# Value projection for four heads at a time, packed bias columns, and a new order of steps in an attention and expert layer

## The chip, the cores and the metric

The kernel runs on one core of a Trainium2 chip. The metric is the device time of one execution in microseconds (us), as a median of several executions. The engines are TensorE (PE; its weight loads are PEld), VectorE (DVE), ScalarE (ACT), GpSimd (POOL) and SyncE (SP, which issues transfers).

## The reference

The layer adds an attention and a mixture of 32 experts (8 chosen per token) to its input. There are 2 batches of 1024 tokens of 128 channels, and 16 heads of 64. What matters here is the attention:

```python
xn = layernorm(x)
q, k = rmsnorm(xn @ Wq) * q_rms_w, rmsnorm(xn @ Wk) * k_rms_w    # per head
v = xn @ Wv
gate = softplus(einsum('bthd,hd->bht', k, u_n) / sqrt(D))
bias = -max(i - j, 0) * omega_eff[h] * gate[b, h, j]             # j <= i, else -inf
attn = softmax(q @ k.T / sqrt(D) + bias)
out = x + (attn @ v) @ Wproj + experts(xn)
```

## The kernel before

The work is cut into 16 stages, each for one pair of heads of one batch (and for two experts). A stage has 12 steps; in each, TensorE computes two blocks of transposed scores, ACT exponentiates them, and TensorE multiplies the block of the step before with the values. Between them stands the preparation of later pairs: the row maxima of the next pair (24 blocks of scores into the two banks SM, reduced on DVE), its bias rows and values, and the projection, norm and gate of the pair after that. All this preparation shares two PSUM banks, XB, in turn: the list PERIOD gives the order in which they are used, and a use waits until the use before it in the same bank has been read out. Each engine runs its instructions in the order written.

Of the kernel before, what the change touches and what calls it, by code (L numbers as in the profile page):

```python
# [72 lines left out]
PREP = ["k0", "k1", "q0", "q1", "nk0", "nk1", "nq0", "nq1", "gate"]  # L73
PERIOD = [("aug0", 1), ("aug1", 1), ("q0", 2), ("q1", 2), ("sum1", -1), ("mx", 0), ("v0", 1), ("pr0", -1), ("pr1", -1),
          ("nk0", 2), ("nk1", 2), ("mgu", 0), ("nq0", 2), ("nq1", 2), ("gate", 2), ("v1", 1), ("mrow", 1), ("meo", 0),
          ("sum0", 0), ("k0", 3), ("k1", 3)]
ORDER = [(_n, 0) for _n in PREP + ["aug0", "aug1"]] + [(_n, 1) for _n in PREP[:-1]]
ORDER += [("mrow", 0), ("v0", 0), ("v1", 0), ("gate", 1), ("k0", 2), ("k1", 2)]
for _s in range(NPAIR):
    ORDER += [(_n, _s + _d) for _n, _d in PERIOD if 0 <= _s + _d < NPAIR]  # L80
# [17 lines left out]
def layer(nc, x, w3, wproj, qw, kw, om, u, gwt, gup, dwn, cst, augq, out):  # L98
# [3 lines left out]
    with ctx:  # L102
# [35 lines left out]
        R = ACC[:, 3 * T:4 * T].rearrange("p (j r) -> p j r", r=P)  # L138
# [5 lines left out]
        vraw = sb("wv_raw", [P, P])  # L144
        vh, vl = sb("wv_hi", [P, P], r32), sb("wv_lo", [P, P], r32)
# [10 lines left out]
        V = [sb(f"v{i}", [P, TB, 2, D]) for i in range(2)]  # L156
# [6 lines left out]
        biased = sb("causal_scores", [P, 2, CH], bf16)  # L163
# [20 lines left out]
        def inside(host, *sizes):  # L184
# [46 lines left out]
            "bias_ready", "bias_rows_0", "bias_rows_1",  # L231
# [30 lines left out]
        def _(sp):  # L262
# [13 lines left out]
            def load_wv(p):  # L276

                if p < NPAIR:
                    wait(sp, S["wv_hi_ready"], p)
                    wait(sp, S["wv_lo_ready"], p)  # L280
                    sp.dma_start(vraw[:, :], w3[pair(p), :, 2 * P:3 * P]).then_inc(S["wv_in"], 16)
# [51 lines left out]
            for s in range(NPAIR):  # L333
                if s + 1 < NPAIR:
                    spread(s + 1)
                load_w(s + 3)
                load_experts(s)
                load_wv(s + 2)
# [18 lines left out]
        def _(pe):  # L357
# [45 lines left out]
            def gate(p):  # L403

                pe.wait_ge(S["qk_ready"], 4 * p + 2)
                pe.wait_ge(S["u2_ready"], p + 1)
                o = spare("gate", p)
                for j in range(TB):
                    last = mm(o[:, 2 * j:2 * j + 2], RAW[:, 1, j * P:(j + 1) * P], U2[:, :], start=True, stop=True)  # L409
                last.then_inc(S["spare_ready"], 1)  # L410

            def bias_rows(p):

                pe.wait_ge(S["bias_ready"], p + 1)
                for c in range(2):
                    o = spare(f"aug{c}", p)
                    for j in range(4):
                        last = nc.tensor.transpose(o[:, j * P:(j + 1) * P], R[:, 4 * c + j, :], ident)  # L418
                    last.then_inc(S["spare_ready"], 1)

            def max_chunk(p, g):
# [5 lines left out]
                if g == 0:  # L427
                    pe.wait_ge(S["bias_rows_0"], 2 * (p + 1))
                    pe.wait_ge(S["bias_rows_1"], 2 * (p + 1))
# [24 lines left out]
            def values_product(s, i):  # L454
# [3 lines left out]
                if i == 0:  # L458
                    pe.wait_ge(S["v_ready"], 2 * (s + 1))
# [3 lines left out]
                for a in range(2):  # L463
                    last = mm(AV[D * a:D * a + D, q0:q0 + w], V[b][:, jb, a, :], probs(s, i)[:, a, :],  # L464
# [11 lines left out]
            def moe_step(s, step):  # L476
# [7 lines left out]
                elif step == 6:  # L484
# [60 lines left out]
            gate(0)  # L545
# [16 lines left out]
            values(0, 0)  # L562
            values(0, 1)
            gate(1)
# [3 lines left out]
            for s in range(NPAIR):  # L568
                nxt, prep = s + 1 < NPAIR, s + 2 < NPAIR
                for i in range(NC):  # L570
# [39 lines left out]
                    if i == 9 and nxt:  # L610
                        values(s + 1, 1)
# [23 lines left out]
        def _(act):  # L635
# [15 lines left out]
            def split_values(p):  # L651

                act.wait_ge(S["wv_in"], 16 * (p + 1))
                if p > 0:
                    act.wait_ge(S["spare_ready"], use("v1", p - 1)[1])
# [144 lines left out]
            take_bias(0)  # L800
# [8 lines left out]
            max_row(0)  # L809
            round_off(1, 0)  # L810
            softplus(1)
# [6 lines left out]
            for s in range(NPAIR):  # L818
                nxt, prep = s + 1 < NPAIR, s + 2 < NPAIR
                for i in range(NC):  # L820
# [29 lines left out]
                    if i == 10 and prep:  # L850
                        split_values(s + 2)
# [10 lines left out]
        def _(dve):  # L862
# [7 lines left out]
            def diag(row0):  # L870

                return bass.AP(ACC[:, :].tensor, 3 * T + AUG + row0, [[4 * T, P], [P + 1, TB], [32, 2]])

            def gate_bias(p):
# [19 lines left out]
                Rv = R[:, :, AUG:AUG + 64].rearrange("p j (a r) -> p j a r", a=2)  # L894
                v.tensor_copy(Rv[:, :, :, 16].bitcast(r32), j3).then_inc(S["gs"], 1)
# [441 lines left out]
```

## Time and profile before

| | before |
|---|---|
| time, median of 3 (lowest to highest) | 846.06 us (841.22 to 849.31) |
| the profiled execution: its time, and its span | 849.96 us, 847.9 us |
| mean granted TensorE clock, as a share of full speed | 0.923 |
| PE busy, 3778 instructions | 776.9 us, 92% |
| PEld busy | 469.2 us, 55% |
| DVE busy, 1249 instructions | 458.6 us, 54% |
| ACT busy, 909 instructions | 452.2 us, 53% |
| POOL busy, 266 instructions | 397.4 us, 47% |
| value projection matmuls (L362, L363, L364 with 128 columns) | 384 |
| DVE copies of the values (L931) | 32, mean 687 ns |
| DVE copies of the bias rows (L922) | 32, mean 692 ns |
| one stage, from bias transposes to bias transposes on PE | 390.03 to 434.83, 44.8 us |

Busy time is the time in which an engine had an instruction running. Matmuls are pipelined, so one starts before the record of the one ahead of it ends: how fast they follow is read from the differences of their start times, not from the length of one.

### The profile page before, as it was taken

Reading aid. Unit: us, or ns where it says so; the run is one execution under the profiler, and the core shown is the slowest. Engines: PE = TensorE matmul, PEld = TensorE weight load, DVE = VectorE, ACT = ScalarE, POOL = GpSimd, SP = SyncE. Lnnn points to the kernel's source line nnn. Section 1 sums busy time; section 2 is a strip of 40 time slices with the busy share of each in tenths; the row PEclk is TensorE's granted clock in tenths of the full one; section 3 lists DMA queues with packets and bytes.
Section 4 is the critical chain, followed back from the end, with each engine's and each line's share of the span. In section 5 each row is a group of like instructions: output and inputs, shape, how many; then the busy total and the mean of one; then the engine's idle time right before and its main releaser. Section 6 shows DMA issues by size and latency. Waiting matters only on the chain.

```text
span 847.9 us, 11770 instructions
## 1 busy us (share of the span) xinstructions
PE 776.9 (92%) x3778; PEld 469.2 (55%) x3778; DVE 458.6 (54%) x1249; ACT 452.2 (53%) x909; POOL 397.4 (47%) x266
## 2 busy tenths in 40 slices
PE   2648899999999999999999999999999999999994
PEld 2434656566555656565565655556565656565541
DVE  6664565554637364553737364564747364656412
ACT  2323366555666555555665555565665556554450
POOL 1020247362645546362645546372646447273651
PEclk9856599989999898989999898999999799999996
DMA  5181531708052350707162350808071352617004
GB/s 147 32 194 20 118 73 20 171 1 178 13 130 60 72 119 12 178 1 159 32 132 59 66 125 7 183 1 179 12 154 38 76 114 48 137 21 161 18 6 106
DMA packets 42041, 71.60 MB, mean 84 GB/s; under 512 B 6747, under 2 KB 27995, under 8 KB 41980
## 3 DMA queue, kind: packets, MB, share of 16 engines
q1 hardware_dynamic: 35324, 66.00, 33.9%
q0 software_dynamic: 6144, 4.72, 3.4%
q8 instruction: 31, 0.51, 0.3%
q14 instruction: 30, 0.25, 0.1%
q10 hardware_dynamic: 512, 0.13, 0.1%
HBM read 14.17 MB, written 5.65 MB: 23 GB/s over the span
## 4 chain that ended last, share of the span: by engine, by line
PE 68%; DMA 9%; DVE 9%; SPq 9%; issue 2%; ACT 2%; POOL 0%; DVEq 0%; ACTq 0%; POOLq 0%
PE AV L464 15%; PE SM L431 10%; PE ST L446 8%; PE XB L401 7%; PE ST L447 6%; DMA w_raw<-in_w 6%; SPq L294 4%; PE XB L409 3%; PE XB L473 3%; PE XB L362 3%; SPq L299 3%; SPq L290 2%; PE XB L363 2%; PE XB L364 2%; PE XB L491 2%
## 5 line engine op out<-in xcount | busy, mean ns | idle before, releaser
L1240 POOL TENSOR_TENSOR prob_sums<-prob_sums,probs 128x1024 f32<-128x1024 f32 (+3 forms) x112 | 212.4, 1897 | 150.2 <-ACT probs L758 132.5
L431 PE MATMUL SM<-KM,QM 96*128 96x512 f32 (+3 forms) x384 | 167.5, 442 | 16.9 <-DVE row_max_halves L947 9.7
L758 ACT ACTIVATE probs<-ST 128x512 f32<-128x512 f32 (+3 forms) x320 | 133.1, 461 | 87.7 <-PE ST L452 56.7
L944 DVE CUSTOM_DVE_ANT_0 causal_scores<-SM,causal_of_max 128x128 bf16<-128x128 f32 (+3 forms) x256 | 123.8, 489 | 103.1 <-PE SM L431 95.1
L446 PE MATMUL ST<-cross 128*128 128x512 f32 (+3 forms) x384 | 143.2, 380 | 6.2 <-ACT prob_sums L758 4.5
L464 PE MATMUL AV<-probs,v 128*64 128x512 f32 (+3 forms) x640 | 143.0, 527 | 0.5 <-ACT probs L758 0.5
L431 PEld LDWEIGHTS SM<-KM,QM 96*128 96x128 f32 x384 | 73.2, 192 | 114.3 <-issue 43.3
L447 PE MATMUL ST<-QM,KM 97*128 97x512 f32 (+3 forms) x384 | 133.7, 355 | 0.0
L947 DVE TENSOR_REDUCE row_max_halves<-SM 128x1 f32<-128x512 f32 x128 | 88.3, 690 | 40.0 <-PE SM L431 39.5
L446 PEld LDWEIGHTS ST<-cross 128*128 128x128 f32 x384 | 75.2, 196 | 51.7 <-issue 23.5
L1226 POOL DMA_INDIRECT residual_and_experts<-expert_rows,slot_token_pair x32 | 51.9, 1622 | 80.7 <-DMA residual_and_experts<-expert_rows,slot_token_pair 78.2
L1206 POOL TENSOR_TENSOR qk_lo<-qk,qk_hi 128x1024 f32<-128x1024 f32 x32 | 75.8, 2370 | 28.7 <-ACT qk_hi L688 28.7
L447 PEld LDWEIGHTS ST<-QM,KM 97*128 97x128 f32 x384 | 75.6, 197 | 7.1 <-issue 0.2
L401 PE MATMUL XB<-qk_sq,consts 128*128 128x512 f32 x128 | 65.3, 635 | 9.5 <-DVEq L915 8.3
L678 ACT ACTIVATE qk_sq<-XB,eps 128x512 f32<-128x512 f32 x64 | 43.5, 680 | 53.4 <-PE XB L401 53.3
L665 ACT ACTIVATE qk<-XB 128x512 f32<-128x512 f32 x64 | 38.3, 598 | 36.5 <-PE XB L364 33.2
L1214 POOL COPY slot_token_pair<-slot_token 128x2 uint32<-128x2 uint32 x16 | 3.1, 197 | 105.2 <-DMA residual_and_experts<-expert_rows,slot_token_pair 99.4
L912 DVE SCALAR_TENSOR_TENSOR qk<-qk,qk_norm_weights,XB 128x512 f32<-128x512 f32 x64 | 47.6, 744 | 8.2 <-ACT XB L680 3.7
L922 DVE CAST KM<-XB 32x512 fp32r<-32x512 f32 x32 | 22.2, 692 | 49.1 <-PE XB L418 48.5
L978 DVE TENSOR_TENSOR prob_sums<-prob_sums,probs 128x768 f32<-128x768 f32 (+2 forms) x48 | 33.1, 690 | 26.7 <-ACT probs L758 19.2
L464 PEld LDWEIGHTS AV<-probs,v 128*64 128x64 f32 x640 | 32.7, 139 | 24.0 <-issue 14.2
L931 DVE COPY v<-XB 128x512 f32<-128x512 f32 x32 | 22.0, 687 | 42.5 <-PE XB L364 42.5
(137 smaller groups left out, 1218.5 us busy)
## 6 DMA issues: line engine op xcount, KB each, us to landing
cross<-qk_hi SPq DMA_DIRECT2D x64, 256.0 KB
cross<-qk_lo SPq DMA_DIRECT2D x64, 256.0 KB, 6.7
KM<-qk_hi SPq DMA_DIRECT2D x32, 256.0 KB, 3.8
QM<-qk_hi SPq DMA_DIRECT2D x32, 256.0 KB, 4.6
w_gate_up<-in_gup SPq DMA_DIRECT2D x16, 192.0 KB, 6.2
w_raw<-in_w SPq DMA_DIRECT2D x16, 128.0 KB, 7.3
w_down<-in_dwn SPq DMA_DIRECT2D x16, 96.0 KB, 6.7
token_table<-attn_out_T SPq DMA_DIRECT2D x1, 1280.0 KB, 5.7
```

What stands on the lines that cost most here:

```text
L401: mm(o, blk_ones, SQ[:, t, c * CH:(c + 1) * CH], start=True, stop=True).then_inc(S["spare_ready"], 1)
L431: mm(SM[:, g % 2, 0:w], QM[b][0:MROW, a, ib * P:(ib + 1) * P], KM[b][0:MROW, a, j0:j0 + w], start=True, stop=True).then_inc(S["max_scores" ...
L446: mm(o, KX[b][:, a, keys], QX[b][:, a, q0:q0 + w], start=True, stop=False)
L447: last = mm(o, KM[b][0:MROW + 1, a, keys], QM[b][0:MROW + 1, a, q0:q0 + w], start=False, stop=not diag)
L464: last = mm(AV[D * a:D * a + D, q0:q0 + w], V[b][:, jb, a, :], probs(s, i)[:, a, :], start=(jb == 0), stop=(jb == 4 * c + 3))
L758: fn(probs(s, i)[:, a, :], ST[:, a, 0:w], ACT.Exp).then_inc(S["probs_ready"], 1)
L912: v.scalar_tensor_tensor(half, half, qwk[:, 2 - t:3 - t], XB[:, bank, :], op0=ALU.mult, op1=ALU.mult).then_inc(S["qk_ready"], 1)
L944: v.tensor_tensor_reduce(biased[:, g % 2, 0:w], SM[:, g % 2, 0:w], causal[:, CH - w:CH], 1.0, NEG, ALU.add, ALU.max, o).then_inc(S["max_ta ...
L947: v.tensor_reduce(o, SM[:, g % 2, 0:w], axis=AX.X, op=ALU.max).then_inc(S["max_taken"], 1)
L1206: g_.tensor_tensor(LO[:, t, :], RAW[:, t, :], HI[:, t, :].bitcast(f32), ALU.subtract).then_inc(S[("lo_q_ready", "lo_k_ready")[t]], 1)
L1226: g_.indirect_dma_start(out=total, out_offset=bass.IndirectOffsetOnAxis(ap=idxc[s % 2][:, e:e + 1], axis=0), in_=YW[:, e, :], in_offset=No ...
L1240: g_.tensor_tensor(sums, sums, probs(s, i), ALU.add).then_inc(S["sums_added"], 1)
```

## The change

The values are now projected for the two pairs of heads 2m and 2m+1 together, with 256 columns to a matmul, over two stages: 12 matmuls in each of stages 0 to 13, and 24 before the first stage. The bias columns of two token blocks stand side by side in one 128 x 128 tile, so that four transposes make what eight made; their rows are all copied by DVE (four copies), where ACT copied half before. The masked scores of the row maxima are written back into their PSUM bank instead of an SBUF tile. The gate's eight matmuls are issued in groups of three, three and two over steps 7 and 8, the softplus and the read-out that follow come in step 9, and several other pieces move by a step. PERIOD has 20 uses of the two banks a stage in place of 21.

```diff
--- before.py
+++ after.py
-PREP = ["k0", "k1", "q0", "q1", "nk0", "nk1", "nq0", "nq1", "gate"]
-PERIOD = [("aug0", 1), ("aug1", 1), ("q0", 2), ("q1", 2), ("sum1", -1), ("mx", 0), ("v0", 1), ("pr0", -1), ("pr1", -1),
-          ("nk0", 2), ("nk1", 2), ("mgu", 0), ("nq0", 2), ("nq1", 2), ("gate", 2), ("v1", 1), ("mrow", 1), ("meo", 0),
-          ("sum0", 0), ("k0", 3), ("k1", 3)]
-ORDER = [(_n, 0) for _n in PREP + ["aug0", "aug1"]] + [(_n, 1) for _n in PREP[:-1]]
-ORDER += [("mrow", 0), ("v0", 0), ("v1", 0), ("gate", 1), ("k0", 2), ("k1", 2)]
+PREP = ["k0", "k1", "q0", "q1", "nk0", "nk1", "nq0", "nq1"]
+PERIOD = [("aug", 1), ("sum1", -1), ("q0", 2), ("q1", 2), ("mx", 0), ("pr0", -1), ("pr1", -1), ("va", 0), ("nk0", 2),
+          ("nk1", 2), ("mgu", 0), ("nq0", 2), ("nq1", 2), ("gate", 2), ("vb", 0), ("mrow", 1), ("meo", 0), ("sum0", 0),
+          ("k0", 3), ("k1", 3)]
+USES = {"va": NPAIR - 2, "vb": NPAIR - 2}
+ORDER = [(_n, 0) for _n in PREP + ["gate", "aug"]] + [(_n, 1) for _n in PREP]
+ORDER += [("mrow", 0), ("gate", 1), ("va", -2), ("vb", -2), ("va", -1), ("vb", -1), ("k0", 2), ("k1", 2)]
 for _s in range(NPAIR):
-    ORDER += [(_n, _s + _d) for _n, _d in PERIOD if 0 <= _s + _d < NPAIR]
+    ORDER += [(_n, _s + _d) for _n, _d in PERIOD if 0 <= _s + _d < USES.get(_n, NPAIR)]
...
         acc = ACC[:, 0:N]
-        R = ACC[:, 3 * T:4 * T].rearrange("p (j r) -> p j r", r=P)
+        RT = sb("bias_columns", [P, TB * 64])
+        R = RT[:, :].rearrange("p (j r) -> p j r", r=P)
+        R4 = RT[:, :].rearrange("p (t a r) -> p t a r", a=2, r=32)
         xh, xl = sb("xn_hi", [P, N], r32), sb("xn_lo", [P, N], r32)
...
-        vraw = sb("wv_raw", [P, P])
-        vh, vl = sb("wv_hi", [P, P], r32), sb("wv_lo", [P, P], r32)
+        vraw = sb("wv_raw", [P, 2 * P])
+        vh, vl = sb("wv_hi", [P, 2 * P], r32), sb("wv_lo", [P, 2 * P], r32)
...
-        V = [sb(f"v{i}", [P, TB, 2, D]) for i in range(2)]
+        V = [m.rearrange("p (k t a d) -> p k t a d", k=2, a=2, d=D)
+             for m in (sb("values", [P, 2 * T])[:, :], ACC[:, 2 * T:4 * T])]
...
-        biased = sb("causal_scores", [P, 2, CH], bf16)
...
-            def load_wv(p):
-
-                if p < NPAIR:
-                    wait(sp, S["wv_hi_ready"], p)
-                    wait(sp, S["wv_lo_ready"], p)
-                    sp.dma_start(vraw[:, :], w3[pair(p), :, 2 * P:3 * P]).then_inc(S["wv_in"], 16)
+            def load_wv(m):
+
+                if 2 * m < NPAIR:
+                    wait(sp, S["wv_hi_ready"], m)
+                    wait(sp, S["wv_lo_ready"], m)
+                    for k in range(2):
+                        sp.dma_start(vraw[:, k * P:(k + 1) * P], w3[pair(2 * m + k), :, 2 * P:3 * P]
+                                     ).then_inc(S["wv_in"], 16)
 
             def spread(p):
...
-            def values(p, c):
-
-                if c == 0:
-                    pe.wait_ge(S["wv_hi_ready"], p + 1)
-                    pe.wait_ge(S["wv_lo_ready"], p + 1)
-                o = spare(f"v{c}", p)
-                for j in range(4):
-                    at = batch(p) * T + c * CH + j * P
-                    last = mm3(o[:, j * P:(j + 1) * P], xh[:, at:at + P], xl[:, at:at + P], vh[:, :], vl[:, :])
+            def values(s, h):
+
+                m = s // 2 + 1
+                if s % 2 == 0 and h == 0:
+                    pe.wait_ge(S["wv_hi_ready"], m + 1)
+                    pe.wait_ge(S["wv_lo_ready"], m + 1)
+                o = spare(("va", "vb")[h], s)
+                for j in range(2):
+                    at = batch(2 * m) * T + (4 * (s % 2) + 2 * h + j) * P
+                    last = mm3(o[:, 2 * j * P:2 * (j + 1) * P], xh[:, at:at + P], xl[:, at:at + P], vh[:, :], vl[:, :])
                 last.then_inc(S["spare_ready"], 1)
...
 
-            def gate(p):
-
-                pe.wait_ge(S["qk_ready"], 4 * p + 2)
-                pe.wait_ge(S["u2_ready"], p + 1)
-                o = spare("gate", p)
-                for j in range(TB):
+            def gate(p, blocks):
+
+                if blocks[0] == 0:
+                    pe.wait_ge(S["qk_ready"], 4 * p + 2)
+                    pe.wait_ge(S["u2_ready"], p + 1)
+                    spare("gate", p)
+                o = XB[:, use("gate", p)[0], :]
+                for j in blocks:
                     last = mm(o[:, 2 * j:2 * j + 2], RAW[:, 1, j * P:(j + 1) * P], U2[:, :], start=True, stop=True)
+                if blocks[-1] == TB - 1:
+                    last.then_inc(S["spare_ready"], 1)
+
+            def bias_rows(p):
+
+                pe.wait_ge(S["bias_ready"], p + 1)
+                o = spare("aug", p)
+                for j in range(TB // 2):
+                    last = nc.tensor.transpose(o[:, j * P:(j + 1) * P], R[:, j, :], ident)
                 last.then_inc(S["spare_ready"], 1)
-
-            def bias_rows(p):
-
-                pe.wait_ge(S["bias_ready"], p + 1)
-                for c in range(2):
-                    o = spare(f"aug{c}", p)
-                    for j in range(4):
-                        last = nc.tensor.transpose(o[:, j * P:(j + 1) * P], R[:, 4 * c + j, :], ident)
-                    last.then_inc(S["spare_ready"], 1)
 
...
+                pe.wait_ge(S["max_ready"], 2 * (p + 1))
                 o = spare("mrow", p)
-                pe.wait_ge(S["max_ready"], 2 * (p + 1))
                 nc.tensor.transpose(o[0:2 * TB, 0:P], mcol[:, :], ident).then_inc(S["spare_ready"], 1)
 
             def score_chunk(s, a, i):
...
                         max_chunk(s + 1, maxima[-3 if len(maxima) == 4 else 0])
+                    if i == 8 and prep:
+                        gate(s + 2, range(3, 6))
                     if i > 0:
                         values_product(s, i - 1)
                     elif s > 0:
                         values_product(s - 1, NC - 1)
                     if maxima:
                         max_chunk(s + 1, maxima[-2 if len(maxima) == 4 else 1])
+                    if i == 8 and prep:
+                        gate(s + 2, range(6, 8))
                     if i == 0 and nxt:
                         bias_rows(s + 1)
+                    if i == 1 and s > 0:
+                        row_sums(s - 1, 1)
                     if i == 1 and prep:
                         project(s + 2, 0)
-                    if i == 2 and s > 0:
-                        row_sums(s - 1, 1)
                     if i == 2:
                         moe_step(s, i)
-                    if i == 3 and nxt:
-                        values(s + 1, 0)
-                    if i == 4 and s > 0:
+                    if i == 3 and s > 0:
                         project_out(s - 1)
-                    if i == 5 and prep:
+                    if i == 4 and prep:
+                        values(s, 0)
                         head_norm(s + 2, 1)
-                    if i == 6:
+                    if i == 5:
                         moe_step(s, i)
-                    if i == 7 and prep:
+                    if i == 6 and prep:
                         head_norm(s + 2, 0)
-                    if i == 8 and prep:
-                        gate(s + 2)
                     if len(maxima) == 4:
                         max_chunk(s + 1, maxima[3])
-                    if i == 9 and nxt:
-                        values(s + 1, 1)
+                    if i == 7 and prep:
+                        gate(s + 2, range(0, 3))
+                    if i == 9 and prep:
+                        values(s, 1)
                     if i == 10 and nxt:
                         max_row(s + 1)
                     if i == 10:
...
-
-            def take_bias(p):
-
-                wait(act, S["scores"], 2 * NC * (p - 1))
-                o, free = taken("aug0", p)
-                for a in range(2):
-                    fn(KM[p % 2][AUG:AUG + 32, a, 0:CH], o[AUG + 32 * a:AUG + 32 * a + 32, :],
-                       ACT.Copy).then_inc(S["bias_rows_0"], 1)
-                act.wait_ge(S["bias_rows_0"], 2 * p + 2)
-                act.sem_inc(free, 1)
 
             def max_row(p):
...
                     exponentials(s, i)
-                    if i == 0 and nxt:
-                        take_bias(s + 1)
+                    if i == 1 and s > 0:
+                        inverse_sums(s - 1, 1)
                     if i == 1 and prep:
                         take_projection(s + 2, 0)
-                    if i == 2 and s > 0:
-                        inverse_sums(s - 1, 1)
                     if i == 2:
                         take_gathered(s)
                     if i == 3 and prep:
                         square(s + 2, 0)
                     if i == 3 and s + 3 < NPAIR:
                         split_weights(s + 3)
-                    if i == 5 and prep:
+                    if i == 4 and prep:
                         inverse_rms(s + 2, 1)
-                    if i == 6:
+                    if i == 5:
                         silu(s)
-                    if i == 7 and prep:
+                    if i == 6 and prep:
                         round_off(s + 2, 1)
                         inverse_rms(s + 2, 0)
                     if i == 8 and prep:
+                        round_off(s + 2, 0)
+                    if i == 9 and prep:
                         softplus(s + 2)
-                        round_off(s + 2, 0)
                     if i == 10 and nxt:
                         max_row(s + 1)
                     if i == 10:
                         inverse_sums(s, 0)
-                    if i == 10 and prep:
-                        split_values(s + 2)
+                    if i == 10 and s % 2 == 1 and s + 3 < NPAIR:
+                        split_values((s + 3) // 2)
                     if i == 11 and s + 3 < NPAIR:
                         take_projection(s + 3, 1)
                         square(s + 3, 1)
...
                 dve.wait_ge(S["gs"], step(3))
-                Rv = R[:, :, AUG:AUG + 64].rearrange("p j (a r) -> p j a r", a=2)
-                v.tensor_copy(Rv[:, :, :, 16].bitcast(r32), j3).then_inc(S["gs"], 1)
+                v.tensor_copy(R4[:, :, :, 16].bitcast(r32), j3).then_inc(S["gs"], 1)
                 dve.wait_ge(S["gs"], step(4))
                 v.tensor_tensor(diag(8), g3, diag(0), ALU.subtract)
...
                 wait(dve, S["scores"], 2 * NC * (p - 1))
-                o, free = taken("aug1", p)
+                o, free = taken("aug", p)
                 for a in range(2):
-                    v.tensor_copy(KM[p % 2][AUG:AUG + 32, a, CH:T], o[AUG + 32 * a:AUG + 32 * a + 32, :]
-                                  ).then_inc(S["bias_rows_1"], 1)
-                dve.wait_ge(S["bias_rows_1"], 2 * p + 2)
+                    rows_of = KM[p % 2][AUG:AUG + 32, a, :].rearrange("r (j e q) -> r e j q", e=2, q=P)
+                    for e in range(2):
+                        v.tensor_copy(rows_of[:, e, :, :], o[D * e + 32 * a:D * e + 32 * a + 32, :].rearrange(
+                            "r (j q) -> r j q", q=P)).then_inc(S["bias_rows"], 1)
+                dve.wait_ge(S["bias_rows"], 4 * p + 4)
                 dve.sem_inc(free, 1)
 
-            def take_values(p, c):
-
-                o, free = taken(f"v{c}", p)
-                wait(dve, S["pv_done"], NC * (p - 1))
-                v.tensor_copy(V[p % 2][:, 4 * c:4 * c + 4, :, :], o.rearrange("p (j a d) -> p j a d", j=4, a=2)
-                              ).then_inc(S["v_ready"], 1)
-                dve.wait_ge(S["v_ready"], 2 * p + c + 1)
+            def take_values(s, h):
+
+                m, at = s // 2 + 1, 4 * (s % 2) + 2 * h
+                o, free = taken(("va", "vb")[h], s)
+                wait(dve, S["pv_done"], 2 * NC * (m - 1))
+                v.tensor_copy(V[m % 2][:, :, at:at + 2, :, :].rearrange("p k t a d -> p k t (a d)"),
+                              o.rearrange("p (t k x) -> p k t x", t=2, k=2)).then_inc(S["v_ready"], 1)
+                dve.wait_ge(S["v_ready"], 2 * s + h + 5)
                 dve.sem_inc(free, 1)
 
             def max_chunk(p, g):
...
                 if diag:
-                    v.tensor_tensor_reduce(biased[:, g % 2, 0:w], SM[:, g % 2, 0:w], causal[:, CH - w:CH], 1.0, NEG,
+                    v.tensor_tensor_reduce(SM[:, g % 2, 0:w], SM[:, g % 2, 0:w], causal[:, CH - w:CH], 1.0, NEG,
                                            ALU.add, ALU.max, o).then_inc(S["max_taken"], 1)
...
-                    if i == 6 and prep:
+                    if i == 5 and prep:
                         scale(s + 2, 1)
-                    if i == 8 and prep:
+                    if i == 7 and prep:
                         scale(s + 2, 0)
                     for g in maxima[1:2]:
                         max_chunk(s + 1, g)
                     if i == 0 and nxt:
                         take_bias(s + 1)
-                    if i == 3 and prep:
+                    if i == 2 and prep:
                         gate_vector(s + 2)
-                    if i == 3 and s > 0:
+                    if i == 2 and s > 0:
                         normalise(s - 1, 1)
-                    if i == 3 and nxt:
-                        take_values(s + 1, 0)
-                    if i == 7:
+                    if i == 6:
                         expert_hidden(s)
                     for g in maxima[2:3]:
                         max_chunk(s + 1, g)
-                    if i == 4 and s > 0:
-                        if s == 1:
+                    if i == 4 and prep:
+                        if s == 0:
                             dve.wait_ge(S["acc_zero"], 1)
+                        take_values(s, 0)
+                    if i == 3 and s > 0:
                         add_projection(s - 1)
                     for g in maxima[3:]:
                         max_chunk(s + 1, g)
                     if i in ADDED and i <= HALF_DONE:
                         add(s, i)
                     if i == 9 and prep:
+                        take_values(s, 1)
                         gate_bias(s + 2)
-                    if i == 9 and nxt:
-                        take_values(s + 1, 1)
                     if i == 10:
...
                         split_weights(s + 3)
-                    if i in (7, 9) and s + 2 < NPAIR:
-                        low(s + 2, (9 - i) // 2)
-                    if i == 11 and s + 2 < NPAIR:
-                        split_values(s + 2)
+                    if i in (6, 8) and s + 2 < NPAIR:
+                        low(s + 2, (8 - i) // 2)
+                    if i == 11 and s % 2 == 1 and s + 3 < NPAIR:
+                        split_values((s + 3) // 2)
```

## Rows read from the trace of the kernel before

**Rows 1.** The timeline of PE within one stage: start us, us, engine, line, operation.

```profile
425.88 0.33 PE L362 MATMUL XB<-wv_hi,xn_lo 128*128 128x128 f32 x1
...
427.27 0.34 PE L446 MATMUL ST<-cross 128*128 128x256 f32 x1
427.44 0.28 PE L447 MATMUL ST<-QM,KM 97*128 97x256 f32 x1
427.56 0.28 PE L446 MATMUL ST<-cross 128*128 128x256 f32 x1
...
428.82 0.28 PE L438 MATMUL XB<-consts,row_max 128*16 128x128 f32 x1
...
434.83 1.09 PE L418 MATMUL XB<-consts,attn_out_T 128*128 128x128 f32 x8
```

**Rows 2.** The timeline of DVE in the same stage, first and last gate operation.

```profile
424.96 0.17 DVE L883 SCALAR_TENSOR_TENSOR XB<-XB,gate_work 128x16 f32<-128x16 f32 x1
...
425.97 0.18 DVE L898 TENSOR_TENSOR attn_out_T<-XB,attn_out_T 128x16 f32<-128x16 f32 x1
```

More of the change, by code:

```diff
@@ L230, in layer @@
             "v_ready", "u2_ready", "gate_abs", "gate_exp", "gate_ln", "gs", "causal_ready",
-            "bias_ready", "bias_rows_0", "bias_rows_1",
+            "bias_ready", "bias_rows",
             "max_scores", "max_taken", "max_ready", "mrow_ready", "mrow_in", "scores", "probs_ready",
@@ L337, in _ @@
                 load_experts(s)
-                load_wv(s + 2)
+                if s % 2 == 1:
+                    load_wv((s + 3) // 2)
                 if s >= 1:
@@ L401, in head_norm @@
                     mm(o, blk_ones, SQ[:, t, c * CH:(c + 1) * CH], start=True, stop=True).then_inc(S["spare_ready"], 1)
-            def gate(p):
-                pe.wait_ge(S["qk_ready"], 4 * p + 2)
-                pe.wait_ge(S["u2_ready"], p + 1)
-                o = spare("gate", p)
-                for j in range(TB):
+            def gate(p, blocks):
[5 more added lines that the diff above has]
+                for j in blocks:
                     last = mm(o[:, 2 * j:2 * j + 2], RAW[:, 1, j * P:(j + 1) * P], U2[:, :], start=True, stop=True)
-                last.then_inc(S["spare_ready"], 1)
+                if blocks[-1] == TB - 1:
+                    last.then_inc(S["spare_ready"], 1)
             def bias_rows(p):
                 pe.wait_ge(S["bias_ready"], p + 1)
-                for c in range(2):
-                    o = spare(f"aug{c}", p)
-                    for j in range(4):
-                        last = nc.tensor.transpose(o[:, j * P:(j + 1) * P], R[:, 4 * c + j, :], ident)
-                    last.then_inc(S["spare_ready"], 1)
+                o = spare("aug", p)
+                for j in range(TB // 2):
+                    last = nc.tensor.transpose(o[:, j * P:(j + 1) * P], R[:, j, :], ident)
+                last.then_inc(S["spare_ready"], 1)
             def max_chunk(p, g):
@@ L427, in max_chunk @@
                 if g == 0:
-                    pe.wait_ge(S["bias_rows_0"], 2 * (p + 1))
-                    pe.wait_ge(S["bias_rows_1"], 2 * (p + 1))
+                    pe.wait_ge(S["bias_rows"], 4 * (p + 1))
                 wait(pe, S["max_taken"], 2 * NC * p + g - 1)
@@ L458, in values_product @@
                 if i == 0:
-                    pe.wait_ge(S["v_ready"], 2 * (s + 1))
+                    pe.wait_ge(S["v_ready"], 4 * (s // 2 + 1))
                 if jb == 0:
@@ L463, in values_product @@
                 for a in range(2):
-                    last = mm(AV[D * a:D * a + D, q0:q0 + w], V[b][:, jb, a, :], probs(s, i)[:, a, :],
+                    last = mm(AV[D * a:D * a + D, q0:q0 + w], V[s // 2 % 2][:, s % 2, jb, a, :], probs(s, i)[:, a, :],
                               start=(jb == 0), stop=(jb == 4 * c + 3))
@@ L483, in moe_step @@
                     last.then_inc(S["spare_ready"], 1)
-                elif step == 6:
+                elif step == 5:
                     pe.wait_ge(S["xg_ready"], s + 1)
@@ L544, in _ @@
                 last.then_inc(S["selT_psum"], 1)
-            gate(0)
+            gate(0, range(TB))
             bias_rows(0)
@@ L561, in _ @@
             max_row(0)
-            values(0, 0)
-            values(0, 1)
-            gate(1)
+            gate(1, range(TB))
+            for k in (-2, -1):
+                values(k, 0)
+                values(k, 1)
             project(2, 1)
@@ L649, in split_weights, with split_values @@
                 fn(wh[:, :], wraw[:, :], ACT.Copy).then_inc(S["w_hi_ready"], 1)
[L651 to L655, printed above, removed]
+            def split_values(m):
+                act.wait_ge(S["wv_in"], 32 * (m + 1))
+                if m > 0:
+                    act.wait_ge(S["spare_ready"], use("vb", 2 * m - 3)[1])
                 fn(vh[:, :], vraw[:, :], ACT.Copy).then_inc(S["wv_hi_ready"], 1)
@@ L799, in _ @@
             softplus(0)
-            take_bias(0)
             for t in (1, 0):
@@ L809, in _ @@
             max_row(0)
+            softplus(1)
             round_off(1, 0)
-            softplus(1)
             split_values(1)
@@ L870, in diag @@
             def diag(row0):
-                return bass.AP(ACC[:, :].tensor, 3 * T + AUG + row0, [[4 * T, P], [P + 1, TB], [32, 2]])
+                return bass.AP(RT[:, :].tensor, row0, [[TB * 64, P], [65, TB], [32, 2]])
             def gate_bias(p):
@@ L893, in gate_bias @@
                 dve.wait_ge(S["gs"], step(3))
-                Rv = R[:, :, AUG:AUG + 64].rearrange("p j (a r) -> p j a r", a=2)
-                v.tensor_copy(Rv[:, :, :, 16].bitcast(r32), j3).then_inc(S["gs"], 1)
+                v.tensor_copy(R4[:, :, :, 16].bitcast(r32), j3).then_inc(S["gs"], 1)
                 dve.wait_ge(S["gs"], step(4))
                 v.tensor_tensor(diag(8), g3, diag(0), ALU.subtract)
-                v.tensor_tensor(Rv[:, :, :, 17], j3, Rv[:, :, :, 16], ALU.subtract).then_inc(S["bias_ready"], 1)
+                v.tensor_tensor(R4[:, :, :, 17], j3, R4[:, :, :, 16], ALU.subtract).then_inc(S["bias_ready"], 1)
                 dve.wait_ge(S["bias_ready"], p + 1)
@@ L1120, in _ @@
             scale(1, 0)
-            take_values(0, 0)
-            take_values(0, 1)
             gate_bias(1)
+            for k in (-2, -1):
+                take_values(k, 0)
+                take_values(k, 1)
             find_slots(2)
@@ L1189, in _ @@
             pool.wait_ge(S["rows_ready"], 1)
-            g_.memset(R, 0.0).then_inc(S["bias_zero"], 1)
+            g_.memset(RT[:, :], 0.0).then_inc(S["bias_zero"], 1)
             def split_weights(p):
```

## The prediction

> TensorE bounds the kernel where the change acts: it is busy 92% of the span, and through a whole steady stage, which takes about 44.8 us, the trace leaves it almost without idle time. So what its queue loses in matmuls, the end should gain.
>
> The value projections shrink most. Twelve matmuls of 128 columns fill 425.88 to 427.27, 1.39 us or 0.116 us each; matmuls of 256 columns that follow one another start 0.12 us apart [rows 1]. Width costs almost nothing here, so halving the count from 384 to 192 removes about 192 x 0.116 = 22.3 us, less 1 us for the slightly longer wide ones: 21 us. Bias transposes go from eight to four a stage, half of 1.09 us in each of 16 stages: 8.7 us [rows 1]. The gate matmuls keep their number; in three groups some weight loads should hide behind neighbours, an estimated 0.2 us in 14 stages: 3 us. Together about 33 us.
>
> Something comes back. The row of maxima now uses the bank that the gate's bias work must free, and that work runs only after the second copy of values. With the copy ending near 427.3, and the chain of small VectorE operations taking 1.2 us (424.96 to 426.15) [rows 2], the bank comes free near 428.5, while TensorE would reach the transpose of the row near 428.1, 0.7 us earlier than the 428.82 of before [rows 1]. That is some 0.4 us in 14 stages, 6 us. The bias copies, now four on VectorE at 692 ns, take 2.8 us against about 3.1 us of TensorE work before their bank is needed, so they just fit; I allow 2 us for this and other bank waits. Net: 33 - 8 = 25 us.
>
> The strongest way to a slower end: in-place masking in PSUM and the two extra VectorE copies delay each release of the score banks, so that TensorE stalls 3 us more a stage, 48 us in all against the 33 gained, and the time is about 861 us.
>
> I predict 821 us, with 808 to 835 as the range; chances 0.89 faster by over 1%, 0.08 within 1%, 0.03 slower by over 1%.

## The result, and the profile after

The kernel became slower, where the prediction had it faster. Ratios here and below leave out runs that lie over 1.5% above the fastest of their kernel.

| | before | after |
|---|---|---|
| time, median of 4 runs (lowest to highest) | 845.0 us (841.22 to 849.31) | 875.22 us (870.19 to 883.21) |
| ratio, 95% interval | | 1.036 (1.029 to 1.043) |
| the profiled execution: its time, and its span | 849.96 us, 847.9 us | 870.19 us, 868.4 us |
| mean granted TensorE clock of its span | 0.923 | 0.909 |

From the page of the kernel after: the busy time of each engine.

```profile
PE 762.9 (88%) x3522; PEld 448.5 (52%) x3522; DVE 490.3 (56%) x1281; ACT 430.2 (50%) x869; POOL 395.1 (46%) x258
```

TensorE has 256 instructions fewer and is busy 14 us less (776.9 before), yet the span is 20.5 us longer: its busy share fell from 92% to 88%. The removed work is gone, and more than that was added as idle time and as time at the lower clock. Four stages in a row show both. The columns are the stretch, its length, busy time and count of PE, PEld, DVE, ACT and POOL, then the granted clock, the DMA share and GB/s; a stage runs from its bias transposes to the next. After:

```profile
302.22:352.68 50.46, 47.46 (x218) 27.80 (x216) 27.92 (x71) 26.26 (x54) 25.07 (x16) 0.90 0.36 79
352.68:398.38 45.70, 42.85 (x218) 25.08 (x216) 27.84 (x71) 26.52 (x55) 23.47 (x17) 1.00 0.41 90
398.38:448.67 50.29, 47.50 (x218) 27.82 (x216) 27.87 (x71) 26.33 (x54) 25.34 (x16) 0.90 0.37 79
448.67:494.36 45.69, 42.84 (x218) 25.11 (x216) 27.85 (x71) 26.64 (x55) 23.76 (x17) 1.00 0.41 90
```

The same four stages of the kernel before:

```profile
292.38:340.50 48.12, 47.48 (x233) 28.51 (x232) 25.88 (x69) 27.78 (x57) 24.47 (x17) 0.93 0.38 84
340.50:390.03 49.53, 49.10 (x233) 29.10 (x231) 25.79 (x69) 27.78 (x57) 24.47 (x17) 0.90 0.36 82
390.03:434.83 44.80, 44.34 (x233) 26.73 (x231) 25.78 (x69) 27.79 (x57) 24.47 (x17) 1.00 0.40 90
434.83:483.53 48.70, 47.42 (x233) 28.67 (x231) 25.89 (x69) 27.80 (x57) 24.49 (x17) 0.93 0.38 83
```

Idle time of PE is the length less the busy time. In the stages at full clock (1.00) it is 45.70 - 42.85 = 2.85 us after, and 44.80 - 44.34 = 0.46 us before: the stage has 1.5 us less work and 2.4 us more idle time. In the other stages the clock falls for part of the time: in those of after (0.90) it stands at half for 10.2 us, and they take 4.6 to 4.8 us more than the ones beside them.

Where the idle time lies, in the timeline of PE of one stage after; these lines also answer to those of [rows 1]. The last bracket is the idle time ahead of an instruction and what ended it.

```profile
352.68 0.66 PE L428 MATMUL XB<-consts,bias_columns 128*128 128x128 f32 x4
353.77 0.44 PE L455 MATMUL ST<-cross 128*128 128x384 f32 x1 [0.44 <-ACT prob_sums L761]
...
379.40 0.22 PE L440 MATMUL SM<-KM,QM 96*128 96x128 f32 x1
...
381.97 0.39 PE L440 MATMUL SM<-KM,QM 96*128 96x256 f32 x1 [0.91 <-DVE row_max_halves L947]
382.20 0.73 PE L419 MATMUL XB<-u_pair,qk 128*128 128x2 f32 x6
...
389.03 0.39 PE L369 MATMUL XB<-wv_hi,xn_lo 128*128 128x256 f32 x1
...
389.85 0.28 PE L455 MATMUL ST<-cross 128*128 128x256 f32 x1
...
392.30 0.27 PE L447 MATMUL XB<-consts,row_max 128*16 128x128 f32 x1 [0.89 <-DVEq L900]
```

Six matmuls of 256 columns fill 389.03 to 389.85, 0.82 us, and the other six of the stage 0.71 us; twelve of 128 columns took 1.39 us [rows 1], and a stage had two such dozens. That part of the prediction holds. The four transposes take 0.66 us in place of 1.09, but the scores behind them start 353.77 - 352.68 = 1.09 us after the first transpose, exactly as before (391.12 - 390.03, below): they wait 0.44 us for ACT to empty their bank. Two longer waits are new: 0.91 us at 381.97, just ahead of the gate's first group, and 0.89 us ahead of the row of maxima (392.30). The timeline of DVE in that stage, with the lines that answer to [rows 2], says what TensorE waits for:

```profile
379.74 1.63 DVE L912 SCALAR_TENSOR_TENSOR qk<-qk,qk_norm_weights,XB 128x512 f32<-128x512 f32 x2
381.56 0.30 DVE L947 CUSTOM_DVE_ANT_0 SM<-SM,causal_of_max 128x128 f32<-128x128 f32 x1 [0.19 <-DVE qk L912]
...
390.05 0.69 DVE L934 COPY attn_out_T<-XB 128x512 f32<-128x512 f32 x1 [1.79 <-PE XB L371]
390.89 0.18 DVE L884 SCALAR_TENSOR_TENSOR XB<-XB,gate_work 128x16 f32<-128x16 f32 x1 [0.15 <-DVE attn_out_T L934]
...
391.92 0.18 DVE L898 TENSOR_TENSOR bias_columns<-XB,bias_columns 128x16 f32<-128x16 f32 x1
```

At 379.74 DVE starts the two scalings of q, 1.63 us; the reduction that frees the bank of scores for 381.97 stands behind them in its queue, though its scores (the matmul at 379.40) were there from 379.62 on. At 390.05 it copies the second half of the values, and only then does the chain of small gate operations run (390.89 to 392.10), which frees the bank for the row of maxima.

In the kernel before, the same scaling (420.48) overlapped the gate's block of sixteen matmul records, which kept TensorE at work for 423.63 - 421.93 = 1.70 us. The timelines of PE and DVE in one stage before:

```profile
390.03 1.09 PE L418 MATMUL XB<-consts,attn_out_T 128*128 128x128 f32 x8
391.12 0.44 PE L446 MATMUL ST<-cross 128*128 128x384 f32 x1
...
420.48 1.63 DVE L912 SCALAR_TENSOR_TENSOR qk<-qk,qk_norm_weights,XB 128x512 f32<-128x512 f32 x2
...
421.93 1.84 PE L409 MATMUL XB<-u_pair,qk 128*128 128x2 f32 x16
...
423.63 0.47 PE L431 MATMUL SM<-KM,QM 96*128 96x512 f32 x1
```

Over the whole kernel, the groups of PE (busy us, mean ns, then idle time ahead of them and what ended it), two after, then the first of them before:

```profile
L440 PE MATMUL SM<-KM,QM 96*128 96x512 f32 (+3 forms) x384 | 170.9, 450 | 34.0 <-DVE row_max_halves L947 16.7 <-DVE row_max_halves L950 8.6 <-DVE row_max L947 5.4
...
L447 PE MATMUL XB<-consts,row_max 128*16 128x128 f32 x16 | 4.4, 276 | 13.2 <-DVEq L900 11.3 <-DVEq L915 1.8
```

```profile
L431 PE MATMUL SM<-KM,QM 96*128 96x512 f32 (+3 forms) x384 | 167.5, 442 | 16.9 <-DVE row_max_halves L947 9.7
```

Idle time ahead of the blocks of maxima was 16.9 us before and is 34.0, ahead of the row of maxima 1.7 and is 13.2. The clock is the other part. One stage after, divided where the clock falls and rises:

```profile
426.00:430.00 4.00, 3.09 (x18) 2.10 (x17) 2.79 (x8) 0.60 (x2) 2.69 (x2) 1.00 0.00 0
430.00:440.30 10.30, 10.30 (x35) 6.37 (x35) 2.40 (x7) 3.41 (x8) 6.47 (x3) 0.50 0.00 0
```

The granted clock is at half, 1.2 GHz, for some 10 us, from a little after the 0.91 us wait (427.68 in this stage) and the first gate group (427.90) on.

Over the 13 whole stages 2 to 14, the two kernels in one row each, before first:

```profile
148.80:762.72 613.92, 602.86 (x2999) 361.63 (x2998) 336.08 (x897) 359.81 (x726) 316.66 (x208) 0.95 0.39 85
```

```profile
155.76:786.18 630.42, 592.80 (x2791) 346.67 (x2790) 362.17 (x923) 341.76 (x693) 315.35 (x201) 0.94 0.38 83
```

The granted clock there is 1.00 or 0.50 and nothing between. Before, it stands at 0.50 in nine stretches of 3.4 to 10.2 us, 61 us together; after, in eight of 10.2 us, 82 us together. Such time costs about half of itself (4.6 to 4.8 us of 10.2 in the stages above). Idle time of PE is 613.92 - 602.86 = 11.1 us before and 37.6 us after. So 26.5 us of idle time and about 10 us of clock came in, and work worth an estimated (602.86 - 30.5) - (592.80 - 41) = 20.6 us at full clock went out: together the 16.5 us by which these stages grew.

### The profile page after: what moved, and what is told of

Read it like the earlier page. It is cut to its first block, busy times and chain, and to the rows that moved or that the text cites. A ratio compares the mean times of both kernels' runs of the same rounds, so it can differ in the third digit from the quotient of the medians.

```text
span 868.4 us, 11169 instructions
## 1 busy us (share of the span) xinstructions
PE 762.9 (88%) x3522; PEld 448.5 (52%) x3522; DVE 490.3 (56%) x1281; ACT 430.2 (50%) x869; POOL 395.1 (46%) x258
## 4 chain that ended last, share of the span: by engine, by line
PE 58%; DVE 21%; DMA 6%; ACT 5%; issue 5%; SPq 4%; POOL 1%; DVEq 0%; ACTq 0%; POOLq 0%
PE AV L473 11%; PE SM L440 9%; PE XB L409 6%; PE ST L455 6%; DVE qk L912 5%; PE ST L456 5%; PE XB L419 3%; DVE row_max_halves L950 3%; PE XB L369 3%; DVE SM L947 3%; PE XB L482 3%; DMA w_raw<-in_w 3%; PE XB L517 2%; PE XB L371 2%; PE XB L370 2%
## 5 line engine op out<-in xcount | busy, mean ns | idle before, releaser
L440 PE MATMUL SM<-KM,QM 96*128 96x512 f32 (+3 forms) x384 | 170.9, 450 | 34.0 <-DVE row_max_halves L947 16.7
L947 DVE CUSTOM_DVE_ANT_0 SM<-SM,causal_of_max 128x128 f32<-128x128 f32 (+3 forms) x256 | 126.3, 500 | 100.6 <-PE SM L440 92.3
L455 PE MATMUL ST<-cross 128*128 128x512 f32 (+3 forms) x384 | 149.3, 396 | 7.6 <-ACT prob_sums L761 6.8
L440 PEld LDWEIGHTS SM<-KM,QM 96*128 96x128 f32 x384 | 76.1, 199 | 141.0 <-DVE row_max_halves L950 36.7
L456 PEld LDWEIGHTS ST<-QM,KM 97*128 97x128 f32 x384 | 77.0, 201 | 11.1 <-issue 3.6
L409 PE MATMUL XB<-qk_sq,consts 128*128 128x512 f32 x128 | 68.4, 644 | 9.3 <-DVEq L915 8.2
L473 PE MATMUL AV<-probs,values 128*64 128x512 f32 (+3 forms) x320 | 75.9, 556 | 0.0
L473 PE MATMUL AV<-probs,attn_out_T 128*64 128x512 f32 (+3 forms) x320 | 71.2, 525 | 0.5 <-ACT probs L761 0.5
L924 DVE CAST KM<-XB 32x512 fp32r<-32x512 f32 x64 | 44.0, 688 | 41.9 <-PE XB L428 40.4
L419 PEld LDWEIGHTS XB<-u_pair,qk 128*128 128x128 f32 x256 | 43.7, 237 | 2.1 <-DVE qk L912 1.0
L962 DVE TENSOR_TENSOR y<-AV,inverse_sums 128x512 f32<-128x512 f32 x32 | 22.0, 688 | 33.6 <-ACT inverse_sums L731 33.6
```

The lines of the kernel that those rows point to most:

```text
L409: mm(o, blk_ones, SQ[:, t, c * CH:(c + 1) * CH], start=True, stop=True).then_inc(S["spare_ready"], 1)
L440: mm(SM[:, g % 2, 0:w], QM[b][0:MROW, a, ib * P:(ib + 1) * P], KM[b][0:MROW, a, j0:j0 + w], start=True, stop=True).then_inc(S["max_scores" ...
L455: mm(o, KX[b][:, a, keys], QX[b][:, a, q0:q0 + w], start=True, stop=False)
L456: last = mm(o, KM[b][0:MROW + 1, a, keys], QM[b][0:MROW + 1, a, q0:q0 + w], start=False, stop=not diag)
L473: last = mm(AV[D * a:D * a + D, q0:q0 + w], V[s // 2 % 2][:, s % 2, jb, a, :], probs(s, i)[:, a, :], start=(jb == 0), stop=(jb == 4 * c + 3))
L947: v.tensor_tensor_reduce(SM[:, g % 2, 0:w], SM[:, g % 2, 0:w], causal[:, CH - w:CH], 1.0, NEG, ALU.add, ALU.max, o).then_inc(S["max_taken" ...
```

## The experiments

Theory A: the new order, above all of the gate's work, makes TensorE wait and brings the falls of the clock. Rival B: with less in its queue TensorE is held up by the others wherever it stands. Each kernel was timed beside the kernel before: that took 845.0 us beside the kernel after, 850.8 us (7 runs) beside the next four of the table, and 847.7 us (7 runs) beside the last. The clock column has the mean granted clock of a whole run, lowest to highest; low clock is the time at 0.50 (a dash: not read).

| | time, us (lowest to highest) | ratio to before | clock | stages 2 to 14: idle, low clock |
|---|---|---|---|---|
| after | 875.2 (870.2 to 883.2) | 1.036 (1.029 to 1.043) | 0.895 to 0.909 | 37.6, 82 us |
| gate, its norm and scaling as before, in after | 818.4 (817.3 to 821.3) | 0.964 (0.958 to 0.971) | 0.937 to 0.943 | 15.9, 14 us |
| early read-out, in after | 863.6 (852.0 to 873.7) | 1.009 (0.997 to 1.020) | 0.895 to 0.917 | – |
| new order alone, in before | 894.5 (889.2 to 900.2) | 1.054 (1.045 to 1.062) | 0.886 to 0.901 | 27.6, 106 us |
| early read-out and first group moved, in after | 811.5 (810.0 to 816.8) | 0.957 (0.950 to 0.964) | 0.948 to 0.958 | 20.3, 7 us |
| first group moved alone, in after | 828.9 (824.8 to 831.6) | 0.980 (0.974 to 0.987) | 0.946 to 0.952 | 31.4, 0 us |

### The gate as before, in the kernel after

The second norm, its scaling and the roundings that follow go back with the gate, and so does the early read-out.

```diff
-                    if i == 6 and prep:
+                    if i == 7 and prep:
                         head_norm(s + 2, 0)
+                    if i == 8 and prep:
+                        gate(s + 2, range(TB))
...
-                    if i == 7 and prep:
-                        gate(s + 2, range(0, 3))
...
                     if i == 8 and prep:
+                        softplus(s + 2)
                         round_off(s + 2, 0)
-                    if i == 9 and prep:
-                        softplus(s + 2)
...
-                    if i == 7 and prep:
+                    if i == 8 and prep:
                         scale(s + 2, 0)
...
+                        gate_bias(s + 2)
                         take_values(s, 1)
-                        gate_bias(s + 2)
```

> The changed kernel with one part undone: the eight gate matmuls in one block in step 8, the second norm in step 7, its scaling in step 8, the softplus in step 8, and the gate's bias columns ahead of the second copy of values in step 9, all as in the kernel before. The values for four heads, the packed bias columns and the rest of the new order stay. Theory A (the new place of the gate's work makes TensorE wait, some 0.9 us for VectorE's scaling and 0.6 to 0.9 us for the bank of the row of maxima in each stage, and it brings the longer stretches at the lower clock): both waits vanish, idle time of a stage falls from 2.9 to about 1.2 us, the clock is low as seldom as before, and the time is 820 to 838 us, under the kernel before. Rival B (with less work in its queue TensorE is held up by the other engines wherever it stands, and the clock falls because the engine is less filled): the waits show up elsewhere, and the time stays at 862 to 878 us.

Measured: 818.4 us, 57 us under the kernel after. The two waits are gone: no idle time of TensorE in stages 2 to 14 is over 0.61 us (groups of PE):

```profile
L440 PE MATMUL SM<-KM,QM 96*128 96x512 f32 (+3 forms) x384 | 164.6, 441 | 21.7 <-DVE row_max_halves L945 8.5 <-DVE row_max L942 5.5 <-DVE row_max_halves L942 3.9
...
L447 PE MATMUL XB<-consts,row_max 128*16 128x128 f32 x16 | 4.5, 283 | 1.9 <-DVEq L910 1.9
```

and stages 2 to 14 take 577 us, with little time at the lower clock:

```profile
156.87:734.26 577.39, 561.49 (x2792) 324.76 (x2790) 359.38 (x923) 344.40 (x693) 315.86 (x201) 0.99 0.41 91
```

Theory A holds and B falls: the same reduced work, with the gate where it was, is faster than before. It even came out a little under the expected range, because the clock is low for less time (14 us) than in the kernel before (61 us), where the same time was expected.

### The read-out early, in the kernel after

```diff
                     if i == 8 and prep:
+                        softplus(s + 2)
                         round_off(s + 2, 0)
-                    if i == 9 and prep:
-                        softplus(s + 2)
...
+                        gate_bias(s + 2)
                         take_values(s, 1)
-                        gate_bias(s + 2)
```

> The changed kernel, with the softplus put ahead of the rounding in step 8 and the gate's bias columns ahead of the second copy of values in step 9; the gate stays in three groups. Theory A: only the wait at the row of maxima goes, 0.6 to 0.9 us in 14 stages, about 11 us: 858 to 868 us, with the wait behind the scaling (0.91 us a stage) still there; lower if the stretches at the lower clock become shorter with it. Rival B: the freed 0.8 us turns up as idle time a little later in the stage, and the time stays at 870 to 880 us.

Measured: 863.6 us. The wait at the row of maxima went (1.9 us in all in its trace, from 13.2), the 0.91 us behind the scaling stayed. Its mean granted clock, 0.895 to 0.917, is hardly above that of the kernel after. That is as theory A has it, but against the kernel before the interval holds 1, so by itself it says only that this read-out is the smaller part.

### The new order alone, in the kernel before

Every step moves as in the change (gate, norms, softplus, bias columns, row sums, output projection, first half of the values); values of 128 columns and eight transposes stay.

```diff
-          ("aug0", 1), ("aug1", 1), ("q0", 2), ("q1", 2), ("sum1", -1), ("mx", 0), ("v0", 1), ("pr0", -1), ("pr1", -1),
+          ("aug0", 1), ("aug1", 1), ("sum1", -1), ("q0", 2), ("q1", 2), ("mx", 0), ("pr0", -1), ("pr1", -1), ("v0", 1),
...
+                    if i == 8 and prep:
+                        gate(s + 2, range(3, 6))
...
+                    if i == 8 and prep:
+                        gate(s + 2, range(6, 8))
...
-                    if i == 8 and prep:
-                        gate(s + 2)
...
+                    if i == 7 and prep:
+                        gate(s + 2, range(0, 3))
...
-                    if i == 8 and prep:
+                    if i == 7 and prep:
                         scale(s + 2, 0)
```

> The kernel before with the new order alone: the steps of the norms, the gate in three groups, the late softplus and bias columns, the row sums, the output projection and the first half of the values moved as in the change; the values keep matmuls of 128 columns, the bias columns their eight transposes. Theory A: the new order alone costs it: waits of 0.9 and 0.6 to 0.9 us a stage appear at the same two places, the clock is low for longer, and the time is 866 to 885 us. Rival B: the order is harmless without the removed work, 840 to 852 us.

Measured: 894.5 us, 44 us over the kernel before on that chip, more than expected. The same two waits stand there (groups of PE, then stages 2 to 14):

```profile
L434 PE MATMUL SM<-KM,QM 96*128 96x512 f32 (+3 forms) x384 | 171.7, 452 | 30.1 <-DVE row_max_halves L952 12.8 <-DVE row_max_halves L955 8.6 <-DVE row_max L952 5.3
...
L441 PE MATMUL XB<-consts,row_max 128*16 128x128 f32 x16 | 4.9, 304 | 10.5 <-DVEq L908 8.7 <-DVEq L923 1.8
```

```profile
159.57:811.03 651.46, 623.87 (x2999) 373.11 (x2998) 337.05 (x897) 357.51 (x726) 317.00 (x208) 0.92 0.36 80
```

Its work at full clock, an estimated 623.87 - 106 / 2 = 571 us, is that of before (602.86 - 30.5 = 572 us): the order saves nothing, it adds 16.5 us of idle time and 45 us at the lower clock, which costs about half of that. From this kernel to the kernel after, the rest of the change, the removed work above all, takes 651.46 - 630.42 = 21 us off these stages.

### Early read-out, and the first gate group moved ahead of one block

```diff
+                    if i == 7 and prep:
+                        gate(s + 2, range(0, 3))
                     if len(maxima) == 4:
                         max_chunk(s + 1, maxima[3])
-                    if i == 7 and prep:
-                        gate(s + 2, range(0, 3))
```

with the edit of the early read-out besides.

> As the kernel with the early read-out, and the first group of three gate blocks comes ahead of the last row-maximum block of step 7 instead of behind it, so that TensorE has about 0.6 us of work while VectorE scales. The gate is still in three groups. Theory A with waits alone as the cause: both waits shrink, idle time of a stage falls to about 1.5 us, 848 to 858 us if the clock keeps falling for 10 us at a time, 832 to 845 us if the falls go back to what they were before. If the splitting itself is what the clock answers to, the falls stay at 10 us although the waits are gone. Rival B: 865 us or more.

Measured: 811.5 us, well under the range expected. The gate is still in three groups, so splitting by itself is not what the clock answers to; with both waits short, the clock hardly falls (once, for 6.8 us):

```profile
151.87:727.86 575.99, 555.71 (x2792) 325.93 (x2790) 361.19 (x923) 342.52 (x693) 316.36 (x201) 0.99 0.41 91
```

### The first gate group moved, alone

The edit just shown and nothing else, in the kernel after.

> The changed kernel with a single edit: the first three gate blocks stand ahead of the last row-maximum block of step 7 instead of behind it. The late read-out stays, so the wait of 0.6 to 0.9 us at the row of maxima should stay too, while the one behind VectorE's scaling falls from 0.91 to about 0.35 us as in the kernel with both edits. Theory A1 (the wait behind the scaling, just ahead of the gate's small matmuls, is what makes the clock fall): the falls nearly vanish, and the time is that of the kernel with both edits plus one wait of 0.9 us in 14 stages: 818 to 828 us. Theory A2 (either wait is enough): the clock keeps falling for about 7 us in most stages, starting at the row of maxima, and the time is 845 to 862 us.

Measured: 828.9 us, just above the 828 us that A1 expects at most. The timeline of PE around the moved group, and stages 2 to 14:

```profile
409.05 0.73 PE L419 MATMUL XB<-u_pair,qk 128*128 128x2 f32 x6
410.12 0.38 PE L440 MATMUL SM<-KM,QM 96*128 96x256 f32 x1 [0.35 <-DVE row_max_halves L947]
...
419.76 0.27 PE L447 MATMUL XB<-consts,row_max 128*16 128x128 f32 x1 [0.89 <-DVEq L900]
```

```profile
155.33:740.52 585.19, 553.84 (x2791) 325.52 (x2790) 362.16 (x923) 342.06 (x693) 316.08 (x201) 1.00 0.41 89
```

The wait behind the scaling is 0.35 us instead of 0.91, since the group at 409.05 fills most of it. The wait at the row of maxima is there in full (0.89 us), and yet the clock is at 1.00 through all 13 stages: A2 falls, and what A1 expects came out. Three gate blocks moved by one place take stages 2 to 14 from 630.4 to 585.2 us: 6.2 us of it are idle time, and 592.80 - 553.84 = 39.0 us are the busy time of the same 2791 matmul records, which is the clock. The move changes both the wait and the place of the three blocks, and no run tells which of the two the clock answers to. Against the kernel with both edits these stages take 9.2 us more (585.19 and 575.99): 11.1 us of idle time from the wait at the row of maxima, less 1.9 us of busy time.

## Why the prediction was wrong

**The main cause.** 821 us was predicted and 875.2 measured: the new order of the gate's work, not the smaller work, decided the time. The change brings the scaling of q on VectorE a step forward and puts the gate's first matmuls behind a block of maxima. So in step 7 TensorE asks for a bank of scores that VectorE can only free after 1.63 us of scaling, and has nothing else to do: 0.91 us idle (once 1.28) in each steady stage, that is, in each of the 13 whole stages 2 to 14 of the 16, directly ahead of the gate's small matmuls, and behind it the clock falls to half for 10.2 us in 8 of the 13. With three gate blocks moved ahead of that wait, and nothing else changed, the kernel took 828.9 instead of 875.2 us; with the gate, the norm and scaling ahead of it and its read-out where the kernel before has them, 818.4 us; and the new order alone, with none of the work removed, made the kernel before slower by 44 us (894.5 against 850.8). With only the gate's read-out put back early it still took 863.6 us. What is not shown is how the place of three blocks sets the clock: the move shortens the wait and brings the blocks forward at once.

**TensorE bounds the kernel, so what its queue loses the end gains: the step that failed.** The work did shrink, by an estimated 18 to 21 us at full clock in the 13 steady stages (18 us read from the kernel with the three blocks moved, whose clock stayed at full there). But the prediction took the rest of the queue as if it kept its pace, and priced what moves only where a bank is handed over, at 8 us. Idle time in those stages went from 11.1 to 37.6 us, and time at the lower clock, which costs about half of itself, from 61 to 82 us.

**The move of the scaling to step 7 was not priced at all.** Before, the scaling of q overlapped the gate's block of matmuls, which gave TensorE 1.70 us of work meanwhile. The change brought the scaling a step forward and put the first gate group behind the block of maxima that has to wait for it. TensorE's idle time ahead of all blocks of maxima rose from 16.9 to 34.0 us. In one stage the scores that VectorE was to reduce were there at 379.62, but VectorE began at 381.56, 0.19 us after its scaling had ended. The Trainium skill, "TensorE: Matmul & The Clock Gate", section "Architectural detail: the array is 16× 32×32, not 1× 128×128", says that VectorE takes its instructions strictly in order. The trace agrees: for those 1.94 us the scores were ready and the reduction stood behind the scaling.

**The clock was left out.** The prediction took no term for it, though the kernel before already showed a granted clock of 0.923. In the changed kernel with the three blocks moved, the falls vanish from all 13 steady stages. Of the 45.2 us that those stages gain, 39.0 us are busy time of the same matmuls, which is the clock, and only 6.2 us idle time. The mean granted clock of whole runs says the same: 0.895 to 0.909 in the changed kernel, 0.946 to 0.952 with the blocks moved. The Trainium skill, "TensorE: Matmul & The Clock Gate", section "A second HAM failure mode: psum-queue depth-cycling", tells of a kernel in which frequent short idle times of TensorE between groups of matmuls, as it went round its PSUM banks, made its clock go to and fro between its two levels. The trace agrees only in part. The changed kernel has such idle times, 0.91 us and less for the most part, and the falls; but with the blocks moved 31.4 us of them are left and no fall, and the kernel before had 61 us at the lower clock with 11.1 us idle. So the sum of short idle times does not set the clock here.

**The predicted gain was nearly reached by another way, which is luck.** With the gate put back the kernel took 818.4 us, inside the predicted range of 808 to 835. Its steady stages take 36.5 us less than those of the kernel before, but an estimated 24 us of that is the clock (14 us at the lower level in place of 61), for which the prediction had nothing, and about 17 us the removed work, less 5 us of added idle time.

**The row of maxima waits for the gate's bank: right, but too small.** 0.4 us a stage, 6 us in all, was predicted; it was 0.5 to 0.9 us, 11.3 us in all. With the read-out put back ahead of the second copy of values, all idle time ahead of the row went from 13.2 us to 1.9.

**Bias transposes, 8.7 us: halved, but nothing was gained there.** The four take 0.66 us instead of 1.09, and then TensorE waits 0.44 us for ScalarE to empty the score bank. The scores start 1.09 us after the first transpose in both kernels.

**The value projections, 21 us: right in kind.** A stage's twelve matmuls take 0.71 + 0.82 = 1.53 us where twelve of the old twenty-four alone took 1.39, so about 1.25 us went from a stage; 1.5 us was predicted. All the work that went, the transposes included, is 1.5 us in a stage at full clock (busy 42.85 us where it was 44.34). **The gate in three groups, 3 us: nothing.** The new order alone left the work of the steady stages at an estimated 571 us, where it was 572.

**The feared slower end, banks of scores freed late: the right banks, the wrong reason.** It was put down to masking inside PSUM and two more VectorE copies. The kernel with the gate put back keeps both and takes 818.4 us.

One part isn't accounted for by the steady stages: stage 1 grew from 43.1 to 51.1 us, with a fall of the clock and waits of 1.71 us for the bias rows' bank and 2.65 us for the first gathered rows. The faster variants have it too (51.7 us with the gate put back, 50.6 us with the blocks moved), and it wasn't taken apart.

## What to carry to other kernels

When an engine that bounds the kernel works in order, look at what it can do while each of its partners is busy for long: before a block that waits for a 1.6 us piece on another engine there has to be other work, and a piece moved one step can take that work away. Look at the granted clock of the kernel before and of each variant, stage by stage: here a move that took away 6 us of idle time gave back 39 us of clock. Removed work counts only where nothing else holds the next instruction: look at its other condition first, as with the transposes whose 0.44 us came back as a wait.

## What the runs showed of the hardware

- In the steady stages the falls of the TensorE clock followed the gate's matmuls of 2 columns, wherever these stood. All 30 falls in five kernels began 0.8 to 3.6 us after the first gate matmul of their stage: 9 in the kernel before, 8 in the changed kernel, 4 with the gate put back, 8 with the new order alone, 1 with both the early read-out and the moved blocks. Most stages have these matmuls and no fall, and with the three blocks moved alone there was none in 13.
- A wait just ahead of them went with longer falls, but a fall needs none. The 16 falls of the changed kernel and of the new order alone came behind an idle time of 0.85 to 1.28 us and lasted 6.8 to 17.1 us. The 13 falls of the kernel before and of the kernel with the gate put back came with no idle time of 0.1 us in the ten microseconds ahead, and lasted 3.4 to 10.2 us. What tells those two kernels apart (9 falls and 4), perhaps the value matmuls of 128 columns that follow, wasn't tried.
- An idle time of that length alone brought no fall: with the three blocks moved, 0.89 us ahead of the row of maxima in each stage stood beside a clock at 1.00 throughout.
- The read-out of a masked maximum took 141 ns with its scores written back to PSUM in 32-bit floats, 83 ns with them in SBUF in bf16, 256 times a run. Which of the two differences makes it wasn't tried, and its share of the time wasn't measured by itself.
